# Mixing tables with four channels innermost, in an image transformer on one core

## The chip, the cores and the metric

The kernel runs on one core of one Trainium2 chip. The metric is the device time of one execution in microseconds (us), lower is better. TensorE, VectorE (DVE in the profile), ScalarE (ACT), GpSimd (POOL) and the sync engine (SP), which here issues all transfers, run programs of their own and meet at semaphores.

## The reference

64 images of 3 x 196 x 196 are cut into 14 x 14 patches, which give 196 tokens of width 128, and a class token makes 197. Then come, each behind a layer normalisation and with a residual: an attention with a Gaussian kernel, a layer of 8 experts that choose their tokens, a gated layer that mixes tokens by a causal convolution, and a layer of 8 small experts of which each token takes two. The change touches the convolution and how its coefficients are made:

```python
pos = jnp.arange(0, n, dtype=x.dtype).reshape(n, 1)
hcf = pos @ Wp + bp
for W, bb in ((W1, b1), (W2, b2), (W3, b3)):
    hcf = jax.nn.relu(_srms(hcf)) @ W + bb
coef = jax.nn.relu(_srms(hcf)) @ Wz + bz          # n x 256 channels
decay = GAMMA ** jnp.arange(1, n, dtype=x.dtype)[None, :, None]
a = jnp.concatenate([zero, decay * posc, zero], axis=1)
out = irfft(rfft(v, 2 * n) * rfft(a, 2 * n))[:n]  # out[i] = sum over j <= i of a[i - j] v[j], per channel
```

All values are fp32. The coefficients depend on position and channel alone, not on the image.

## The kernel before

The work runs in five parts, one behind the other: `setup`, `embed_and_attend` (8 groups of 8 images), `experts`, `values_and_mix`, and `finish` (33 steps of 6 token positions). Tokens are kept in two halves of 99 positions (TP = 99, SP = 198).

**Coefficients.** They are made beside group 0 of `embed_and_attend`, in four rounds that are placed by hand into the orders of TensorE, VectorE, ScalarE and GpSimd. `coefficient_layer` with k = 3 multiplies by Wz with channels on partitions: two matmuls of 128 x 198 into the bank pL. `coefficient_out` (VectorE, lines 156 to 162) adds the bias and multiplies by the decay, into `apad`, which has 98 zeros ahead of each channel's 198 taps; VectorE wrote those zeros in `setup`. It is the last thing of group 0 in VectorE's order; behind it stands the statistics of group 1 (line 716). SP waits for it and stores `apad` in one transfer (line 354) into a table in DRAM, 256 rows of 296 values. Behind that in SP's order come the two stores of group 0 (lines 347 and 349) and the pixel loads of group 3 (line 80); the buffer of the first store is written again by VectorE's line 751 in group 1, which waits for that store.

**Mixing.** In `values_and_mix` the values of all images are first made and written to `mixer`, which lies as position, channel, and 4 x 64 for half and image. ScalarE's line 1598 writes there one image at a time, so that neighbouring elements that it writes are a channel, 1 KB, apart. Then the convolution runs over 64 units. A unit is four channels: CPU = 2 columns k of `mixer` in two halves h (channels u * 2 + k and 128 + u * 2 + k). For each channel a Toeplitz table is needed whose partition p starts at tap p of the padded row. It is read straight from DRAM with rows that overlap: `load(u, r)` (line 1458) issues two transfers, one for each h, each 99 partitions x 2 channels of 198 values, into slot r of `toeplitz`, a ring of RT = 8 units. A slot is loaded again when the matmuls of the unit in it are done (`mixed`). The first 8 units are loaded ahead, between the loads of the values.

TensorE waits for a unit's table and for its PSUM bank, and issues 8 matmuls (line 1529): for each k, q and h one of 99 x 64 values (the weights) against 99 x 198 (q = 0) or 99 x 99 (q = 1) of the table. h chooses the half of the array's columns that is used. The profile shows each of these fp32 matmuls as two records, so 16 a unit. ScalarE and VectorE copy the banks back to `mixer` in turns (line 1547). `finish` starts when all units are done. In the profile a tile is named by what the program calls it; line 1461 is the issue of the tables' loads, and `scratch_apad` is the table in DRAM.

## Time and profile before

| | us |
|---|---|
| three runs, median (lowest to highest) | 1602.61 (1601.52 to 1612.51) |
| the profiled execution, its own time | 1603.42 |
| its span in the trace | 1601.6 |
| mean granted TensorE clock | 0.929 of full |
| TensorE busy, share of the span | 1398.1, 87% |
| VectorE busy | 1072.2, 67% |
| ScalarE busy | 875.6, 55% |
| GpSimd busy | 680.9, 43% |

The span runs from the first to the last recorded instruction, the profiled execution's own time has the start and end around it. Times in the trace count from the span's start. One slice of the 40 is 40 us. A matmul that works is counted busy although matmuls overlap, so the sum of records divided by their count is more than their pace.

### The profile page before, as it was taken

The page shows a single profiled execution, that of the slowest core. Times are in us where ns is not written, and L with a number is a line of the kernel's source. Part 1 is how long each engine was busy: PE and PEld are TensorE (multiplying, and loading weights), DVE is VectorE, ACT ScalarE, POOL GpSimd, SP SyncE. Part 2 cuts the span into 40 slices and gives each one's busy share as a digit, 9 for nine tenths or more (in the row PEclk, how much of TensorE's full clock was granted, in tenths as well). Part 3 has the DMA queues.
Part 4 walks back from the last instruction along what each step waited for, and adds up shares of the span by engine and source line. Part 5 has one row for each costly group of instructions (what it writes and reads, how often), then busy time and mean ns, then how long its engine had stood idle before and what let it go on. Part 6 is the DMA issues. An engine that isn't in the chain of part 4 may idle for free. (4 is left out here: it accounts for less than half of the span.)

```text
span 1601.6 us, 30680 instructions
## 1 busy us (share of the span) xinstructions
PE 1398.1 (87%) x9020; PEld 1205.2 (75%) x9020; DVE 1072.2 (67%) x3930; ACT 875.6 (55%) x2030; POOL 680.9 (43%) x678
## 2 busy tenths in 40 slices
PE   2799989989983887888878869997999999999998
PEld 2698889888972565556665647775899999999997
DVE  0566675657564768989888777522677777777776
ACT  2467766756652466666667759611444444444443
POOL 0111221222023777887779320000555556555563
PEclk9899989989975899899999969998999999999999
DMA  5303321331015314222442134475111111111110
GB/s 171 133 1 142 132 88 49 132 133 41 0 42 162 114 37 113 75 71 79 113 112 62 52 103 119 133 239 157 28 41 44 44 42 37 39 44 44 42 37 15
DMA packets 171396, 130.62 MB, mean 82 GB/s; under 512 B 10326, under 2 KB 166277, under 8 KB 168629
## 3 DMA queue, kind: packets, MB, share of 16 engines
q1 hardware_dynamic: 171316, 129.70, 27.1%
q8 instruction: 33, 0.54, 0.1%
q14 instruction: 47, 0.38, 0.1%
HBM read 96.87 MB, written 32.81 MB: 81 GB/s over the span
## 5 line engine op out<-in xcount | busy, mean ns | idle before, releaser
L1805 PE MATMUL ps_f<-f_xnT_parts,l_wide 128*128 128x384 f32 x891 | 180.2, 346 | 1.6 <-DVE f_h L2031 1.6
L1793 POOL TENSOR_TENSOR f_lexp<-f_consts,f_lsub 128x24 f32<-128x24 f32 x33 | 137.8, 4175 | 91.4 <-DVE f_lsub L1981 91.4
L1048 POOL TENSOR_SCALAR selection<-wanted_tokens,token_of_row 99x392 fp32r<-99x392 f32 x120 | 154.2, 1299 | 6.7 <-DMA wanted_tokens<-scratch_slots 6.7
L1805 PEld LDWEIGHTS ps_f<-f_xnT_parts,l_wide 128*128 128x128 f32 x891 | 151.4, 188 | 1.8 <-issue 1.8
L433 PE MATMUL ps_tokens<-pixelsT,patch_wT 112*128 112x224 f32 (+1 forms) x560 | 138.0, 401 | 10.0 <-ACT pixelsT L565 6.1
L386 POOL TENSOR_TENSOR ln_var_eps<-ln_meanvar,ln_eps 99x4 f32<-99x4 f32 x64 | 13.2, 207 | 300.1 <-DVE ln_meanvar L721 298.9
L1107 PE MATMUL ps_e_ring<-expert_hidden,e_w 128*128 128x392 f32 x256 | 107.2, 546 | 32.4 <-ACT expert_hidden L1225 32.4
L433 PEld LDWEIGHTS ps_tokens<-pixelsT,patch_wT 112*128 112x128 f32 (+1 forms) x560 | 117.7, 218 | 15.5 <-ACT pixelsT L565 7.8
L1891 ACT ACTIVATE f_gate<-ps_f 128x384 f32<-128x384 f32 x132 | 65.0, 492 | 104.5 <-PE ps_f L1805 103.4
L1815 PE MATMUL ps_f<-l_down,f_hidden 128*128 128x128 f32 x792 | 110.2, 283 | 0.0
L1107 PEld LDWEIGHTS ps_e_ring<-expert_hidden,e_w 128*128 128x128 f32 x256 | 50.4, 204 | 78.4 <-ACT expert_hidden L1225 36.7
L1058 POOL TENSOR_TENSOR expert_rows_parts<-expert_rows,expert_rows_parts 98x512 fp32r<-98x512 f32 x64 | 82.0, 1284 | 61.6 <-ACT expert_rows_parts L1245 61.5
L1815 PEld LDWEIGHTS ps_f<-l_down,f_hidden 128*128 128x128 f32 x792 | 96.0, 192 | 4.0
L1124 PE MATMUL ps_e_ring<-expert_rows_parts,onehot 98*99 98x256 f32 x512 | 77.3, 296 | 22.6 <-issue 18.0
L1308 DVE TENSOR_SCALAR onehot<-token_iota,slot_idx 98x198 fp32r<-98x198 f32 x256 | 96.2, 427 | 0.0
L1100 PE MATMUL ps_e_hidden<-expert_in,e_w 128*128 128x392 f32 x256 | 93.5, 493 | 0.7 <-DVE expert_in L1341 0.7
L1124 PEld LDWEIGHTS ps_e_ring<-expert_rows_parts,onehot 98*99 98x99 f32 x512 | 67.6, 174 | 30.4 <-issue 23.5
L1225 ACT ACTIVATE expert_hidden<-ps_e_hidden,e_bias_cols 128x392 f32<-128x392 f32 x128 | 67.8, 581 | 37.1 <-PE ps_e_hidden L1100 37.0
L563 ACT COPY pixelsT<-ps_pixelsT 126x448 f32<-126x448 f32 x56 | 29.9, 534 | 105.0 <-PE ps_pixelsT L422 105.0
L1240 ACT ACTIVATE expert_rows<-ps_e_ring,slot_gate 98x128 f32<-98x128 f32 x256 | 73.2, 368 | 19.3 <-PE ps_e_ring L1115 11.9
L1529 PE MATMUL ps_v<-toeplitz,mixer_values 99*64 99x198 f32 (+1 forms) x1024 | 75.8, 295 | 6.9 <-DMA toeplitz<-scratch_apad 2.9
L1137 PE MATMUL ps_e_ring<-selection,xn_parts 99*128 99x392 f32 x256 | 72.8, 422 | 10.1 <-POOL selection L1048 8.3
(209 smaller groups left out, 3563.7 us busy)
## 6 DMA issues: line engine op xcount, KB each, us to landing
pixels<-in_x SPq DMA_DIRECT2D x24, 1200.5 KB
toeplitz<-scratch_apad SPq DMA_DIRECT2D x128, 153.1 KB
wanted_tokens<-scratch_slots SPq DMA_DIRECT2D x16, 606.4 KB
scratch_h<-front_rows SPq DMA_DIRECT2D x8, 792.0 KB
scratch_xn<-xn SPq DMA_DIRECT2D x8, 792.0 KB
xn_rows<-scratch_xn SPq DMA_DIRECT2D x8, 792.0 KB
h_rows<-scratch_h SPq DMA_DIRECT2D x8, 792.0 KB
front_rows<-scratch_xs SPq DMA_DIRECT2D x16, 396.0 KB
```

Of the source, the lines that this page charges most:

```text
L433: x = nc.tensor.matmul(pO[:, 0:2 * ROWS], wT[0:n * PX, c, :], xT[0:n * PX, jp % 2, c, :], start=c == 0, stop=c == len(CH) - 1)
L1048: x = nc.gpsimd.tensor_scalar(sel[:, b, q, :], wanted[:, b // HALF, b % HALF, :], tc[:, q:q + 1], None, ALU.is_equal)
L1058: nc.gpsimd.tensor_tensor(vp[:, b % 2, :, 1, :], vr_[:, b % 2, :, :], vp[:, b % 2, :, 0, :].bitcast(F32), ALU.subtract).then_inc(vlr, 1)
L1100: x = nc.tensor.matmul(hid[2 * (e % 2) + c][:, 0:GI * KTOP], w1[:, e, c * D:(c + 1) * D], ex[:, e, :, :].rearrange("p b k -> p (b k)"), st ...
L1107: x = nc.tensor.matmul(slot(f"out{e}")[:, 0:GI * KTOP], w2[:, e, c, :], hm[:, e % 2, c, :], start=c == 0, stop=c == 1)
L1124: x = nc.tensor.matmul(slot(f"spread{b}")[0:TP, q * 2 * D:(q + 1) * 2 * D], hot[:, b, j, q * TP:(q + 1) * TP], vp[:, b % 2, j, :, :].rearr ...
L1240: x = nc.scalar.activation(vr_[:, b % 2, j, :], slot(f"rows{b}")[0:SLOT2, j * D:(j + 1) * D], ACT.Copy, scale=slot_gate[:, bass.ds(c, 1)])
L1308: x = nc.vector.tensor_scalar(hot[:, b, j, :], tok[:, :], slot_idx[:, c:c + 1], None, ALU.is_equal)
L1529: x = nc.tensor.matmul(o, mixer[0:TP, u * CPU + k, (2 * q + h) * B:(2 * q + h + 1) * B], toep[:, r, h, k, 0:SP - q * TP], start=q == 0, st ...
L1793: nc.gpsimd.tensor_tensor(lexp[:, :, :].rearrange("p j e -> p (j e)"), cons[:, 2, :], lsub[:, :, :].rearrange("p j e -> p (j e)"), ALU.pow ...
L1805: x = nc.tensor.matmul(psum(s)[:, 0:COL], w["wide"][:, a, c], xnp[:, b, :], start=p == 0, stop=p == 2)
L1815: x = nc.tensor.matmul(psum("down")[:, j * D:(j + 1) * D], gu[:, i, j * D:(j + 1) * D], w["down"][:, i, :], start=False, stop=i == NC1 - 1 ...
```

## The change

The table in DRAM is laid out anew: for each unit u of four channels, the padded position n, and innermost the four channels (h, k). A partition's row of a unit is then one run of 198 x 4 values, 3168 bytes, and one transfer brings the unit. In SBUF the slot is [198, 2, 2], so TensorE's moving operand takes every fourth value, at a step of 16 bytes. To make such a table, the last layer of the coefficients is turned (positions on partitions: 99 x 256 twice), the bias is a row that is broadcast, the decay a column, and VectorE first adds the bias in the new order and then multiplies by the decay. The store becomes two transfers, one for each half of the positions, in runs of 16 bytes, and a third for the zeros. SP waits for the three of them where it waited for one, at the end of the part.

```diff
--- before.py
+++ after.py
@@ -86,10 +86,10 @@
 def coefficient_buffers(m):
 
     return {
-        "w3": m.sb("coef_w", [D, 3, D]), "wz": m.sb("coef_wz", [D, 2 * D]), "rows": m.sb("coef_rows", [TP, 5, D]), "bz": m.sb("coef_bz", [D, 2]),
-        "decay": m.sb("decay", [D, SP]), "half": m.sb("one_half", [TP, 2]), "posi": m.sb("posi", [TP, 2], I32), "posf": m.sb("posf", [TP, 2]),
+        "w3": m.sb("coef_w", [D, 3, D]), "wz": m.sb("coef_wz", [D, 2 * D]), "rows": m.sb("coef_rows", [TP, 5, D]), "bz": m.sb("coef_bz", [TP, 2 * D]),
+        "decay": m.sb("decay", [TP, 2]), "half": m.sb("one_half", [TP, 2]), "posi": m.sb("posi", [TP, 2], I32), "posf": m.sb("posf", [TP, 2]),
         "hc": m.sb("hc", [TP, 2, D]), "hn": m.sb("hn", [TP, 2, D]), "ss": m.sb("hc_ss", [TP, 2]),
-        "hT": m.sb("hT", [D, SP]), "apad": m.sb("apad", [D, 2, TP - 1 + SP]),
+        "hT": m.sb("hT", [D, SP]), "taps": m.sb("taps", [TP, 2, D // CPU, 2, CPU]), "zero": m.sb("taps_before", [D // CPU, (TP - 1) * 2 * CPU]),
         **{n: m.sem(f"coef_{n}") for n in ("loads", "iota", "steps", "root", "turned", "copied", "mm", "stored")},
     }
 
@@ -99,9 +99,9 @@
     for i in range(3):
         sp.dma_start(co["w3"][:, i, :], t[f"L1_attn_W{i + 1}"]).then_inc(co["loads"], 16)
     sp.dma_start(co["wz"][:, :], t["L1_attn_Wz"]).then_inc(co["loads"], 16)
+    sp.dma_start(co["bz"][:, :], t["L1_attn_bz"].rearrange("(a p) -> a p", a=1).broadcast_to([TP, 2 * D])).then_inc(co["loads"], 16)
     for i in range(2):
-        sp.dma_start(co["bz"][:, i:i + 1], t["L1_attn_bz"][i * D:(i + 1) * D].rearrange("(p a) -> p a", a=1)).then_inc(co["loads"], 16)
-    sp.dma_start(co["decay"][:, :], t["decay"].broadcast_to([D, SP])).then_inc(co["loads"], 16)
+        sp.dma_start(co["decay"][:, i:i + 1], t["decay"][:, i * TP:(i + 1) * TP].rearrange("a p -> p a")).then_inc(co["loads"], 16)
     for i, n in enumerate(("Wp", "bp", "b1", "b2", "b3")):
         v = t["L1_attn_" + n]
         v = v if n == "Wp" else v.rearrange("(a p) -> a p", a=1)
@@ -156,9 +156,15 @@
 def coefficient_out(nc, v, co, pmm):
 
     v.wait_ge(co["mm"], 4)
+    taps = lambda i: co["taps"][:, i, :, :, :].rearrange("p u h k -> p h u k")
+    three = lambda x: x.rearrange("p (h u k) -> p h u k", h=2, k=CPU)
     for i in range(2):
-        nc.vector.scalar_tensor_tensor(out=co["apad"][:, i, TP - 1:TP - 1 + SP], in0=pmm[:, i * SP:(i + 1) * SP], scalar=co["bz"][:, i:i + 1],
-                                       in1=co["decay"][:, :], op0=ALU.add, op1=ALU.mult).then_inc(co["steps"], 1)
+        x = nc.vector.tensor_tensor(taps(i), three(pmm[0:TP, i * 2 * D:(i + 1) * 2 * D]), three(co["bz"][:, :]), ALU.add)
+    x.then_inc(co["steps"], 1)
+    v.wait_ge(co["steps"], COEF_STEPS * 4 + 1)
+    for i in range(2):
+        x = nc.vector.tensor_scalar(co["taps"][:, i, :, :, :], co["taps"][:, i, :, :, :], co["decay"][:, i:i + 1], None, ALU.mult)
+    x.then_inc(co["steps"], 1)
     v.wait_ge(co["steps"], COEF_STEPS * 4 + 2)
 
 
@@ -185,7 +191,7 @@
         if k < 3:
             x = nc.tensor.matmul(p[0:TP, i * D:(i + 1) * D], co["hT"][:, i * TP:(i + 1) * TP], co["w3"][:, k, :], start=True, stop=True)
         else:
-            x = nc.tensor.matmul(p[:, i * SP:(i + 1) * SP], co["wz"][:, i * D:(i + 1) * D], co["hT"][:, :], start=True, stop=True)
+            x = nc.tensor.matmul(p[0:TP, i * 2 * D:(i + 1) * 2 * D], co["hT"][:, i * TP:(i + 1) * TP], co["wz"][:, :], start=True, stop=True)
     x.then_inc(co["mm"], 1)
 
 
@@ -245,7 +251,7 @@
 
             @block.vector
             def _(v):
-                nc.vector.memset(co["apad"][:, :, :], 0.0)
+                nc.vector.memset(co["zero"][:, :], 0.0)
 
 
 def embed_and_attend(nc, m, t, keep, pixels, co, front):
@@ -351,7 +357,11 @@
                 sp.wait_ge(cutr, JP)
                 load_pixels(sp, t, pixels, 2, 0)
                 sp.wait_ge(co["steps"], COEF_STEPS * 4 + 2)
-                sp.dma_start(t["apad"].rearrange("(a p) n -> p a n", p=D), co["apad"][:, :, :]).then_inc(co["stored"], 16)
+                four, width = 2 * CPU, (TP - 1 + SP) * 2 * CPU
+                for i in range(2):
+                    dst = bass.AP(t["apad"].tensor, (TP - 1 + i * TP) * four, [[four, TP], [width, D // CPU], [1, four]])
+                    sp.dma_start(dst, co["taps"][:, i, :, :, :].rearrange("p u h k -> p u (h k)")).then_inc(co["stored"], 16)
+                sp.dma_start(bass.AP(t["apad"].tensor, 0, [[width, D // CPU], [1, (TP - 1) * four]]), co["zero"][:, :]).then_inc(co["stored"], 16)
                 store(0)
                 sp.wait_ge(cutr, JP + JP)
                 load_pixels(sp, t, pixels, 3, 1)
@@ -365,7 +375,7 @@
                 store(6)
                 store(7)
                 sp.wait_ge(stored, 32 * NG + 32)
-                sp.wait_ge(co["stored"], 16)
+                sp.wait_ge(co["stored"], 48)
 
             @block.gpsimd
             def _(pool):
@@ -1441,7 +1451,7 @@
         xsT = l.sb("v_xsT", [D, nb, SP])
         pre = l.sb("v_pre", [TP, nb, 2, 2 * D])
         warm = l.sb("v_silu_warm", [D, 1])
-        toep = l.sb("toeplitz", [TP, RT, 2, CPU, SP])
+        toep = l.sb("toeplitz", [TP, RT, SP, 2, CPU])
         pT = [l.ps(f"ps_v_T{i}", [D, 512]) for i in range(nb)]
         pV = [l.ps(f"ps_v{i}", [D, 512]) for i in range(nb)]
         ident, w_in = keep["ident"], w["in"]
@@ -1456,9 +1466,8 @@
                 ap = t["apad"]
 
                 def load(u, r):
-                    for h in range(2):
-                        src = bass.AP(ap.tensor, u * (CPU * width) + h * D * width, [[1, TP], [width, CPU], [1, SP]])
-                        sp.dma_start(toep[:, r, h, :, :], src).then_inc(tin[r], 16)
+                    src = bass.AP(ap.tensor, u * (2 * CPU * width), [[2 * CPU, TP], [1, SP * 2 * CPU]])
+                    sp.dma_start(toep[:, r, :, :, :].rearrange("p n h k -> p (n h k)"), src).then_inc(tin[r], 16)
 
                 for i, n in enumerate(("gate", "up")):
                     sp.dma_start(raw[:, i * E1 * F1:(i + 1) * E1 * F1].rearrange("d (e h) -> d e h", h=F1), t["L1_ffn_W_" + n].rearrange("e d h -> d e h")).then_inc(raw_in, 16)
@@ -1520,14 +1529,14 @@
                 pe.wait_ge(prer, B + nb)
                 for u in range(nu):
                     r = u % RT
-                    pe.wait_ge(tin[r], 32 * (u // RT) + 32)
+                    pe.wait_ge(tin[r], 16 * (u // RT) + 16)
                     pe.wait_ge((outa, outd)[u % 2], u // 2 + 1)
                     for k in range(CPU):
                         for q in range(2):
                             for h in range(2):
                                 o = pV[r % 4][h * B:(h + 1) * B, k * SP + q * TP:(k + 1) * SP]
                                 x = nc.tensor.matmul(o, mixer[0:TP, u * CPU + k, (2 * q + h) * B:(2 * q + h + 1) * B],
-                                                     toep[:, r, h, k, 0:SP - q * TP], start=q == 0, stop=q == 1, skip_group_check=True)
+                                                     toep[:, r, 0:SP - q * TP, h, k], start=q == 0, stop=q == 1, skip_group_check=True)
                     x.then_inc(mixed, 1)
 
             def turned_(eng, copy, sem, it, b):
```

## Rows read from the trace of the kernel before

**Rows 1.** the page, busy time of TensorE and the 40 slices of DMA

```profile
PE 1398.1 (87%) x9020; PEld 1205.2 (75%) x9020; DVE 1072.2 (67%) x3930; ACT 875.6 (55%) x2030; POOL 680.9 (43%) x678
...
DMA  5303321331015314222442134475111111111110
GB/s 171 133 1 142 132 88 49 132 133 41 0 42 162 114 37 113 75 71 79 113 112 62 52 103 119 133 239 157 28 41 44 44 42 37 39 44 44 42 37 15
```

**Rows 2.** busy time in stretches of 12 us of the mixing stage

```profile
1034.00:1046.00 12.00, 10.91 (x150) 8.49 (x146) 2.86 (x5) 1.96 (x4) 0.00 (x0) 1.00 0.76 231
...
1082.00:1094.00 12.00, 11.11 (x152) 8.64 (x150) 2.30 (x5) 2.46 (x5) 0.00 (x0) 1.00 0.77 241
```

**Rows 3.** the tiles toeplitz and ps_v; first and last start in us

```profile
L1529 PE MATMUL ps_v<-toeplitz,mixer_values x1024: 247/288/383, 1023.9 to 1104.5; 99*64 99x99 f32 x86, 99*64 99x198 f32 x85
L1461 SPq DMA_DIRECT2D toeplitz<-scratch_apad x128: 292/372/1681, 954.9 to 1098.0; - x128
...
  DMA toeplitz<-scratch_apad: 16.2, 56
...
L1547 DVE COPY mixer_values<-ps_v x32: 570/572/572, 1026.4 to 1104.9; 128x396 f32 x32
```

**Rows 4.** groups of instructions by form, 1022 to 1106 us

```profile
L1529 PE MATMUL ps_v<-toeplitz,mixer_values 99*64 99x198 f32 x512 | 67.3, 342 | 6.9 <-DMA toeplitz<-scratch_apad 2.9 <-ACT mixer_values L1598 1.9
...
L1547 DVE COPY mixer_values<-ps_v 128x396 f32 x32 | 18.3, 572 | 64.4 <-PE ps_v L1529 64.4
L1547 ACT COPY mixer_values<-ps_v 128x396 f32 x32 | 15.7, 490 | 64.5 <-PE ps_v L1529 64.5
```

**Rows 5.** the timeline of the stage's start; start, length, engine

```profile
1023.94 11.33 PE L1529 MATMUL ps_v<-toeplitz,mixer_values 99*64 99x198 f32 x176 [1.88 <-ACT mixer_values L1598]
...
1035.68 0.56 PE L1529 MATMUL ps_v<-toeplitz,mixer_values 99*64 99x198 f32 x4 [0.41 <-DMA toeplitz<-scratch_apad]
```

**Rows 6.** DMA queues, 1036 to 1100 us

```profile
DMA packets 20321, 15.34 MB, mean 240 GB/s; under 512 B 1070, under 2 KB 20315, under 8 KB 20315
...
q1 hardware_dynamic: 20315, 15.25, 76.0%
```

**Rows 7.** DMA queues, 30 to 60 us: packets, MB, share

```profile
q1 hardware_dynamic: 485, 4.97, 40.6%
```

**Rows 8.** groups of ScalarE by form, whole span

```profile
L1240 ACT ACTIVATE expert_rows<-ps_e_ring,slot_gate 98x128 f32<-98x128 f32 x256 | 73.2, 368 | 19.3 <-PE ps_e_ring L1115 11.9 <-POOL expert_rows_parts L1058 7.1
...
L575 ACT COPY pixels_cut<-pixels 112x1176 f32<-112x1176 f32 x56 | 66.5, 1189 | 0.3 <-PEq L203 0.3
...
L1598 ACT ACTIVATE mixer_values<-v_pre 99x512 f32 x48 | 52.1, 1101 | 2.1 <-DVE v_pre L1560 2.1
...
L1245 ACT CAST expert_rows_parts<-expert_rows 98x512 fp32r<-98x512 f32 x64 | 39.7, 620 | 19.7 <-PE ps_e_ring L1124 18.5
...
L1216 ACT ACTIVATE expert_out<-ps_e_ring,e_bias_cols 128x392 f32<-128x392 f32 x64 | 37.6, 588 | 9.7 <-PE ps_e_ring L1107 9.7
```

**Rows 9.** groups of VectorE by form, whole span

```profile
L697 DVE TENSOR_TENSOR tokensT<-ps_tokens,posT 128x112 f32<-128x112 f32 x112 | 33.4, 344 | 59.4 <-PE ps_tokens L433 59.1
...
L1349 DVE TENSOR_TENSOR h_rows<-ps_e_ring,h_rows 99x256 f32<-99x256 f32 x64 | 27.2, 425 | 2.2
...
L132 DVE TENSOR_TENSOR hc<-ps_logits,coef_rows 99x128 f32<-99x128 f32 x6 | 1.4, 281 | 0.0
```

**Rows 10.** the timeline around the coefficients' output

```profile
118.88 0.72 DVE L160 SCALAR_TENSOR_TENSOR apad<-ps_logits,coef_bz,decay 128x198 f32<-128x198 f32 x2
...
119.95 0.87 DVE L716 BATCH_NORM_STATS2 ln_stats<-h 99x6 f32<-99x128 f32 x4 [0.35 <-DVE apad L160]
120.10 0.42 SPq L347 DMA_DIRECT2D scratch_h<-front_rows  x1
...
124.66 0.92 PE L453 MATMUL ps_ring<-ident,xn 99*128 99x99 f32 x4 [3.10 <-ACT xn1T L600]
```

**Rows 11.** VectorE's timeline at the next group's residual

```profile
160.49 1.13 DVE L751 SCALAR_TENSOR_TENSOR front_rows<-ps_ring,row_inv,h 99x128 f32<-99x128 f32 x4
```

## Prediction

> **What bounds the kernel now.** I read the page first: TensorE is busy for 87% of the span, and the one stretch in which DMA is busy beyond its usual share is the stage this change is about, the mixing stage from 1023.9 to about 1105 us [rows 1]. So I took that stage apart. Its stretches of 12 us show TensorE busy some 11 of 12 us at full granted clock and DMA at a share of 0.76 to 0.77 with 231 to 241 GB/s, unchanged over five stretches of which the first and the last are shown [rows 2]: the reader is to see two resources that are both nearly full. The waits tell which one ends last: the copies out of PSUM wait for TensorE, 64 us each, and TensorE's weight loads and matmuls wait 56 times for a Toeplitz table, 16.2 us in all [rows 3, 4]. The timeline shows the pace without that wait: 176 matmul records, which at 16 a unit is 11 units, in 11.33 us, 1.03 us a unit, and only then the first wait for a transfer [rows 5]. Over the whole stage the first matmul starts at 1023.9 and the last copy at 1104.9 us, 81 us for 64 units, 1.27 us each [rows 3]. From 1036 to 1100 us the queue lands 96 transfers, two a unit, so 48 units in 64 us, 1.33 by count of issues, or 1.28 by bytes (15.25 MB at 0.3136 MB a unit is 48.6 units, with 0.10 MB of instructions beside them) [rows 6]. So the stage is bound by its transfers, with TensorE only a fifth behind: a faster transfer can give at most 64 x (1.27 - 1.03) = 15 us, 1% of the whole.
>
> **The transfers.** Their number falls from two a unit to one and their packets from 396 of 792 bytes to 99 of 3168; the bytes stay. The price of a packet comes from two rows: 20315 packets of 751 bytes on average take a 76.0% share of 16 engines for 64 us, 38.3 ns each [rows 6], and 485 packets of 10.2 KB in the pixel loads take 40.6% for 30 us, 402 ns each [rows 7]. A line through both gives 9.5 ns a packet and 0.0383 ns a byte. A unit is now 396 packets and 22 completions (the 1070 packets under 512 B are 11 for each of the 96 transfers [rows 6]), 418 x 9.5 + 313600 x 0.0383 = 16.0 us of engine time; afterwards 99 and 11, 110 x 9.5 + 12.0 = 13.05 us. Eleven engines carry it before and after, since the outer dimension stays 99. The pace falls by 0.816, from 1.28 to 1.05 us. Its bounds: no gain at all (1.28), if what limits is the bytes read and not the packets; and 0.99 us, if packets cost nothing (12.0 of 16.0, times 1.28, is 0.96, and TensorE's 1.03 hides the rest). I take 1.05, as it is the line through two rows. Issuing is no bound: one transfer takes 0.37 us to issue in the median [rows 3], and there will be half as many.
>
> **TensorE's reads.** The 512 matmuls of the stage (1024 records, two for each matmul) now read rows of 198 or 99 neighbouring fp32 values. Afterwards every value is 16 bytes from the next. No matmul of this kernel reads with a step today, so this is the unknown that decides. A unit is 8 matmuls in two halves of the array that work side by side, each with 2 x 2 x (198 + 99) = 1188 columns of records in 1.03 us: 0.87 ns a column. Lower bound: the step is free. Upper bound from the nearest rows, which are of other engines. ScalarE writes the mixer values with every element 1 KB from the next: 99x512 takes 1101 ns, against 620 ns for a cast of 98x512 side by side, so 0.94 ns more an element, on top of the 0.83 ns that 392 elements less 128 show ((588 - 368)/264) [rows 8]. VectorE adds the positions with an inner step of 14 elements (56 bytes), read and written: 112 elements take 344 ns, where 128 side by side take 281 (line 132); at (425 - 281)/128 = 1.1 ns an element 112 would take 264, so the step costs 80 ns, 0.7 ns an element [rows 9]. Both engines stand at 1.8 ns for an element that has a stretch of memory to itself, twice what their neighbouring elements cost. ScalarE also cuts pixels in runs of 14 elements: 1176 in 1189 ns, no dearer than 0.84 ns each less the start [rows 8]: what costs is not the jump but the lonely element. TensorE's 0.87 ns a column is the same pace as those engines' contiguous one, so an access that takes twice the time would show in full. I take a doubling: 1188 x 1.73 = 2.06 us a unit.
>
> The Trainium skill bears on this twice. "Advanced Engine Details and Errata", section SBUF Cachelines, says that SBUF is fetched in lines of 16 bytes and that at least two hits in a line are needed to hide the fetch; by that each of the new reads, one hit a line, would pay, and the sum would be the doubling above. "SBUF — State Buffer", Door 1, states the same and then puts the free step at 4 fp32 elements, which is just this layout; by that the sum would be the free read, which is the first rival. The rows of the two other engines are all that this trace has on it, and they do not reach the case of exactly 16 bytes.
>
> **Sum of the stage.** With 2.06 us a unit TensorE takes 132 us instead of 81: +51 us. The transfers at 1.05 us then hide wholly under it, so their gain of 64 x 0.22 counts for nothing; what is late next after TensorE is nothing, since the copies (572 and 490 ns a unit, in turns [rows 4]) keep waiting for it.
>
> **The coefficient chain.** TensorE's last layer grows from 2 x 198 to 2 x 256 columns: 116 columns, 2 records each, at 0.87 ns is 0.2 us. VectorE's two operations of 0.72 us in all [rows 10] become four with a wait between: two additions of 99x256 out of PSUM at about 425 ns [rows 9] and two multiplications of about the same, some 1.7 us, so +1.0 us. Queued behind them are the statistics of line 716, which start at 119.95; TensorE has idle time of 3.1 us near there that waits for ScalarE [rows 10], so the delay costs between 0 and 1.2 us; I take 1. The larger add's output goes in pairs of elements and might cost up to 0.7 ns an element more, 0.36 us, in the same bounds. The table's store changes from one transfer of 256 packets to two of 99 x 64 = 6336 packets of 16 bytes and one of 64 packets of zeros. Per engine (11) the 12672 packets are 1152, which at 9.5 ns (the line's price of a packet) are 11 us and at 38.3 ns 44 us. Queued behind on the same queue are both stores of group 0 and the pixels of group 3. VectorE needs the first store back at 160.5 us [rows 11], 40 us after its issue at 120.1 [rows 10], and that store itself needs some 4 us; so 11 us are covered, and only the upper end leaks 44 - 36 = 8 us, if none of the other idle time takes it up. I take 0. The pixels are wanted still later. The memset is smaller and runs before any work; the same number of loads comes in at the start (one bias row broadcast for two columns, two decay columns of 4-byte packets for one broadcast) and their first reader comes in VectorE's program only after all tokens of group 0; I take 0 for these.
>
> **The time.** The profiled execution took 1603.4 us (span 1601.6, and 1.8 us around it), 0.8 above the median of 1602.6. 1603.4 + 51 + 1 = 1655.4, less 0.8: 1654.6; 1654 us for the median.
>
> **Rivals.** (1) The step of 16 bytes is free. Then TensorE's 1.03 us and the transfers' 1.05 us meet: the stage takes 64 x 1.05 + 2 = 69 us instead of 81, the total is 1602.6 - 12 + 1 = 1592 us (1588 with TensorE alone as the bound, 1604 if the transfers gain nothing). For it speaks that TensorE's operand path is not the path of the other two [rows 8, 9], and that the bound of this stage really is the transfer; against it that its pace per fp32 element is the same as theirs. (2) A partly hidden fetch: a lonely element costs more than one column's time but less than two, say 1.2 ns a column: 1.43 us a unit, 91 us, so +10 + 1, 1614 us; this spreads over 1600 to 1640 us. It decides from 1.05 us a unit up, where TensorE passes the transfers. (3) More than a doubling: at ScalarE's dearer price (0.87 + 0.94 = 1.8 ns) a unit takes 2.15 us, and if the two halves of the array, whose values will lie beside each other, get in each other's way, up to four times 1.03, 4.1 us, the stage 138 to 262 us, the total 1660 to 1785 us. Nothing in the trace shows two streams with steps at once. (4) The change does not do what it says: the transfers stay at 1.28 us though their runs are longer, as 11 engines at 240 GB/s might be at a limit of bytes. Against it the pixel loads move 25.5 bytes a nanosecond an engine (10248 / 402) and the tables 19.6 (751 / 38.3). With free reads this gives 1604; with doubled reads it changes nothing.
>
> **Chances and range.** Doubling 0.40 (1640 to 1660 us); free reads 0.36, with (4) inside it at 0.04; partly hidden 0.13; more than a doubling 0.11. One per cent, about what this kernel's runs can tell from no change (they spread from 1601.5 to 1612.5), is 16 us. Free reads gain 11 us in the likeliest form, within 1%, and reach 15 at most, so faster by more gets 0.04; within 1% gets 0.32 and a third of the partly hidden case, 0.37; slower gets 0.59. The range runs from 1588, the low end of free reads, to 1668, and leaves out some 0.1 above. The likeliest case's own range is 1640 to 1660.
>
> **What would show it.** Right: matmul records of the stage near 600 ns for 198 columns where they are 342 [rows 4], the copies' pace at about 2 us, no wait for the tables, DMA share of the stage at half or less, TensorE busy throughout. Rival 1: records unchanged, a pace near 1.05 us, DMA share still above 0.7, GB/s near 295. The transfer's step is right if a unit's 110 packets take some 13 us of engine time (about 125 ns for a data packet). The coefficient step is right if stretches around 120 to 165 us keep their times within 1 us; a wait of VectorE's line 751 group for a store at 160 us would show the store's small packets as dear. I would be wrong in size if a lonely element costs TensorE another multiple than it costs the other engines, and in sign if it costs nothing.

## Result

The changed kernel takes 1663.88 us in the median of 4 runs (1657.63 to 1677.03), the kernel before 1606.91 us (4 runs, 1601.52 to 1612.51): a ratio of 1.0365, 95% interval 1.0288 to 1.0442. It is slower by 57 us. Its profiled execution took 1662.5 us, with a span of 1660.7 us.

The page of the changed kernel, the rows that answer to [rows 1]:

```profile
PE 1458.9 (88%) x9020; PEld 1230.5 (74%) x9020; DVE 1071.4 (65%) x3932; ACT 875.1 (53%) x2030; POOL 681.3 (41%) x678
...
DMA  5207331231116121333222433443111111111111
GB/s 175 119 3 135 130 122 47 89 128 40 39 51 200 51 75 34 109 108 96 65 56 59 116 122 101 147 151 108 40 43 43 43 43 43 43 41 38 40 38 19
```

TensorE is busy for 60.8 us more with the same number of records. The two slices in which DMA stood at 7 and 5, with 239 and 157 GB/s, have become three at 4, 4 and 3, with 108 to 151 GB/s (a slice is now 41.5 us).

Stretches of 12 us of the mixing stage, as in [rows 2] (busy times of PE, PEld, DVE, ACT, POOL, then the granted clock, DMA share, GB/s):

```profile
1046.00:1058.00 12.00, 12.00 (x94) 7.36 (x92) 1.71 (x3) 1.47 (x3) 0.00 (x0) 1.00 0.44 149
...
1130.00:1142.00 12.00, 12.00 (x92) 7.10 (x90) 1.71 (x3) 0.98 (x2) 0.00 (x0) 1.00 0.46 155
```

TensorE never idles, at full granted clock, and gets 94 records done where it got some 151. The tile views of toeplitz and ps_v, as in [rows 3]:

```profile
L1538 PE MATMUL ps_v<-toeplitz,mixer_values x1024: 354/447/547, 1029.2 to 1164.9; 99*64 99x99 f32 x86, 99*64 99x198 f32 x85
L1470 SPq DMA_DIRECT2D toeplitz<-scratch_apad x64: 296/297/543, 960.1 to 1148.4; - x64
...
L1556 DVE COPY mixer_values<-ps_v x32: 570/571/572, 1033.8 to 1165.4; 128x396 f32 x32
```

From the first matmul to the last copy the stage takes 136.2 us where it took 81, 2.13 us a unit. No row of either view names a wait for the tables any more. The groups by form, as in [rows 4]:

```profile
L1538 PE MATMUL ps_v<-toeplitz,mixer_values 99*64 99x198 f32 x512 | 113.8, 531 | 1.9 <-ACT mixer_values L1607 1.9
...
L1556 DVE COPY mixer_values<-ps_v 128x396 f32 x32 | 18.3, 571 | 119.7 <-PE ps_v L1538 119.7
L1556 ACT COPY mixer_values<-ps_v 128x396 f32 x32 | 15.7, 489 | 119.0 <-PE ps_v L1538 119.0
```

A record of 198 columns is 531 ns where it was 342. (Records overlap, so they lengthen by less than the pace does.) So 55 of the 59 us by which the span grew stand in this stage. The stage starts 5.3 us later, 1029.2 for 1023.9. That lies within the scatter of the kernels below: those that run the same instructions up to there start it at 1016.5, 1026.7, 1028.0 and 1029.2 (the changed program and three with other reads), and those with the program of before at 1016.9 to 1032.0. An effect of a microsecond or two cannot be told in it. After the stage the changed kernel is 1.4 us shorter.

The coefficients' part, the timeline that answers to [rows 10] and [rows 11]:

```profile
119.21 0.72 DVE L162 TENSOR_TENSOR taps<-ps_logits,coef_bz 99x256 f32<-99x256 f32 x2
...
119.97 0.62 DVE L166 TENSOR_SCALAR taps<-taps,decay 99x256 f32<-99x256 f32 x2
...
120.61 6.41 SPq L363 DMA_DIRECT2D scratch_apad<-taps  x2
120.94 0.87 DVE L726 BATCH_NORM_STATS2 ln_stats<-h 99x6 f32<-99x128 f32 x4 [0.35 <-DVE taps L166]
...
125.19 0.92 PE L463 MATMUL ps_ring<-ident,xn 99*128 99x99 f32 x4 [3.10 <-ACT xn1T L610]
...
127.06 10.94 SPq L364 DMA_DIRECT2D scratch_apad<-taps_before  x1
```

```profile
161.03 1.13 DVE L761 SCALAR_TENSOR_TENSOR front_rows<-ps_ring,row_inv,h 99x128 f32<-99x128 f32 x4
```

The statistics start 1.0 us later (the additions themselves start 0.3 later), TensorE's next transposes 0.5 us later, and the residual of group 1 at 161.0 instead of 160.5. The DMA queue from 120 to 140 us shows the store's 12672 small packets:

```profile
DMA packets 12878, 0.39 MB, mean 19 GB/s; under 512 B 12706, under 2 KB 12874, under 8 KB 12874
...
q1 hardware_dynamic: 12874, 0.35, 104.7%
```

SP got its next transfer, the first store of group 0, out at 138.0 instead of 120.1, 18 us later, and the row at 161 us, which needs it, names no wait.

### The profile page after: what moved, and what is told of

It is laid out like the page before. It is cut to its first block and busy times, and to the rows that moved or that the text cites. A ratio compares the mean times of both kernels' runs of the same rounds, so it can differ in the third digit from the quotient of the medians.

```text
span 1660.7 us, 30508 instructions
## 1 busy us (share of the span) xinstructions
PE 1458.9 (88%) x9020; PEld 1230.5 (74%) x9020; DVE 1071.4 (65%) x3932; ACT 875.1 (53%) x2030; POOL 681.3 (41%) x678
## 5 line engine op out<-in xcount | busy, mean ns | idle before, releaser
L1538 PE MATMUL ps_v<-toeplitz,mixer_values 99*64 99x198 f32 (+1 forms) x1024 | 136.0, 444 | 1.9 <-ACT mixer_values L1607 1.9
L1538 PEld LDWEIGHTS ps_v<-toeplitz,mixer_values 99*64 99x64 f32 x1024 | 82.7, 156 | 55.3 <-issue 47.8
L1068 POOL TENSOR_TENSOR expert_rows_parts<-expert_rows,expert_rows_parts 98x512 fp32r<-98x512 f32 x64 | 82.4, 1291 | 71.5 <-ACT expert_rows_parts L1255 71.5
L1134 PE MATMUL ps_e_ring<-expert_rows_parts,onehot 98*99 98x256 f32 x512 | 82.0, 308 | 22.8 <-issue 20.0
L1556 DVE COPY mixer_values<-ps_v 128x396 f32 x32 | 18.3, 571 | 119.7 <-PE ps_v L1538 119.7
L1134 PEld LDWEIGHTS ps_e_ring<-expert_rows_parts,onehot 98*99 98x99 f32 x512 | 72.6, 185 | 30.5 <-issue 25.9
```

Of the source, the lines that this page charges most:

```text
L1068: nc.gpsimd.tensor_tensor(vp[:, b % 2, :, 1, :], vr_[:, b % 2, :, :], vp[:, b % 2, :, 0, :].bitcast(F32), ALU.subtract).then_inc(vlr, 1)
L1134: x = nc.tensor.matmul(slot(f"spread{b}")[0:TP, q * 2 * D:(q + 1) * 2 * D], hot[:, b, j, q * TP:(q + 1) * TP], vp[:, b % 2, j, :, :].rearr ...
L1538: x = nc.tensor.matmul(o, mixer[0:TP, u * CPU + k, (2 * q + h) * B:(2 * q + h + 1) * B], toep[:, r, 0:SP - q * TP, h, k], start=q == 0, st ...
```

## Experiments

"Stage" is from the first matmul of the mixing stage to the start of its last copy, as above. Kernels named b_ are the kernel before with an edit, those named a_ the changed one. The totals are single runs beside the median of one or several runs of the kernel before on the same chip, except where an interval is given. Single totals can't be told apart below some 15 us, since the kernel before itself spreads over 1596.5 to 1615.3; the stage's length is what is compared.

| kernel | stage us | us a unit | total us | before us |
|---|---|---|---|---|
| before / changed | 81.0 / 136.2 | 1.27 / 2.13 | 1606.9 / 1663.9 | |
| b_step2 | 80.8 | 1.26 | 1603.6 | 1603.2 |
| b_step3 | 103.9 | 1.62 | 1626.4 | 1603.2 |
| b_step4 | 136.3 | 2.13 | 1657.0 | 1603.2 |
| b_step8 | 138.3 | 2.16 | 1663.2 | 1606.7 |
| a_contig | 73.9 | 1.15 | 1588.0 | 1603.2 |
| a_halves_apart / b_halves_apart | 139.3 / 82.4 | 2.18 / 1.29 | 1664.6 / 1610.8 | 1606.7 |
| b_whole_array / a_whole_array | 137.9 / 142.1 | 2.15 / 2.22 | 1652.6 / 1668.2 | 1603.8 |
| b_96_and_3 | 85.1 | 1.33 | 1611.4, ratio 1.0034 (1.0004 to 1.0064) | 1606.7 |
| b_256_steps | 80.2 | 1.25 | 1604.6 | 1603.8 |
| c_pairs | 75.1 | 1.17 | 1594.3, ratio 0.9936 (0.9913 to 0.9959) | 1603.8 |

**The step alone, at four sizes.** My theory: an element that is alone in 16 bytes costs TensorE double. The edit to the kernel before (STEP is 2, 3 or 4 values of 4 bytes, START a place in the same slot; only the matmul's moving operand is shown):

```diff
-toep[:, r, h, k, 0:SP - q * TP]
+toep[:, r, :, :, :].rearrange("p h k n -> p (h k n)")[:, START:START + STEP * (SP - q * TP - 1) + 1:STEP]
```

> The kernel before with its own tables and transfers, in which every matmul of the mixing stage reads its 198 or 99 columns at a step of 8 bytes from the same slot (the products are therefore of other taps). Theory (an element costs TensorE double when it is alone in 16 bytes): two elements still share 16 bytes, so 1.03 us a unit without waits, the stage stays at 81 us bound by the transfers, matmul records of 198 columns near 342 ns. Rival (the cost grows with the step, whatever is shared): about a third of the full penalty, 1.4 us a unit, stage near 90 us. Rival (the new shape of the transfers slows TensorE's reads, not the step): 81 us, as before.

> The same at a step of 12 bytes (again other taps are multiplied). Theory (alone in 16 bytes costs double): of four elements two share 16 bytes or none does, three stretches of 16 bytes for four elements; between 1.5 and 2.1 us a unit, stage 97 to 136 us. Rival (cost grows with the step): two thirds of the penalty, 1.76 us a unit, stage near 113 us. Rival (only 16 bytes and more costs): 1.03 us a unit, stage 81 us. Rival (the transfers' shape): 81 us.

> The kernel before with its own tables and transfers (396 packets of 792 bytes a unit), matmuls of the mixing stage reading at a step of 16 bytes (other taps are multiplied). Theory (the step alone costs): 2.13 us a unit as in the changed kernel, stage 136 us, total near 1603 + 55 = 1658 us. Rival (the longer runs of the transfers, or the coefficients' part, cost it): stage 81 us, total near 1603 us.

The stretch from 1046 to 1058 us of b_step2, b_step3 and b_step4, in this order:

```profile
1046.00:1058.00 12.00, 11.77 (x150) 8.74 (x148) 2.85 (x5) 2.02 (x5) 0.00 (x0) 1.00 0.75 234
```

```profile
1046.00:1058.00 12.00, 12.00 (x123) 11.18 (x121) 2.28 (x4) 1.96 (x4) 0.00 (x0) 1.00 0.71 203
```

```profile
1046.00:1058.00 12.00, 12.00 (x94) 7.29 (x92) 1.14 (x2) 1.47 (x3) 0.00 (x0) 1.00 0.54 147
```

The step of 16 bytes on the old transfers gives the changed kernel's 2.13 us a unit and its 94 records, with none of the other edits in it: the new transfers and the coefficients cost nothing in this stage. A step of 8 bytes leaves the stage at 81 us, but only because the transfers bound it. TensorE's own pace shows in the first 192 records (12 units) of two kernels below, before the first wait for a table: a_contig, with neighbouring elements, and c_pairs, with a step of 8 bytes, in this order:

```profile
1016.53 12.34 PE L1538 MATMUL ps_v<-toeplitz,mixer_values 99*64 99x198 f32 x192 [1.88 <-ACT mixer_values L1607]
```

```profile
1022.55 13.04 PE L1537 MATMUL ps_v<-toeplitz,mixer_values 99*64 99x198 f32 x192 [1.88 <-ACT mixer_values L1606]
```

That is 1.03 us a unit against 1.09: a step of 8 bytes costs TensorE some 6%, 0.91 ns a column instead of 0.87. At 12 bytes a column costs 1623 / 1188 = 1.37 ns, at 16 bytes 2130 / 1188 = 1.79 ns. At 12 bytes three pieces of 16 bytes serve four columns, and 0.75 x 1.79 is 1.34; at 8 bytes half a piece gives 0.90, just above TensorE's own 0.87 and near the 0.91 measured. The rival of a cost that grows with the step itself had a third of the penalty at 8 bytes, 1.4 us a unit. To see whether the step counts beyond 16 bytes, the same with 32:

```diff
-toep[:, r, h, k, 0:SP - q * TP]
+toep[:, r, :, :, :].rearrange("p h k n -> p (h k n)").rearrange("p (n a b) -> p b a n", a=2, b=4)[:, 2 * h + k, 0:2 - q, :]
```

> The kernel before with its tables and transfers, matmuls of the mixing stage reading at a step of 32 bytes, 99 columns at a time (other taps are multiplied). By what steps of 4, 8, 12 and 16 bytes have shown, a unit costs 1.79 ns for each stretch of 16 bytes that a column row touches and 0.87 ns for each column, whichever is more. Theory (a fetch of 16 bytes is the unit of cost): one stretch a column as at 16 bytes, 2.13 us a unit, stage 136 us. Rival (the cost grows with the step): near twice the penalty, 3.2 us a unit, stage over 200 us.

It gave 2.16 us a unit: one piece a column, whether the next one lies beside it or not. The bill is 1.8 ns for each piece of 16 bytes.

**One read or two at once.** The two halves of the array read at the same time. Does each read pay, or do they get in each other's way?

```diff
-                    for k in range(CPU):
-                        for q in range(2):
-                            for h in range(2):
+                    for h in range(2):
+                        for k in range(CPU):
+                            for q in range(2):
```

> The changed kernel with the matmuls of a unit in another order: all of one half of the array's columns, then all of the other, so that the two halves hardly work side by side. Theory A (each half's read pays double by itself): nearly 2 x 2.13 = 4.2 us a unit, stage near 270 us, total near 1795 us. Theory B (the two halves share the memory's accesses, and that is what doubled it): a half alone reads at 0.87 ns a column, so 2.0 to 2.13 us a unit as now, stage 130 to 136 us.

> The kernel before in that same order of matmuls, reading neighbouring elements. It shows what the order alone costs: if the halves work side by side today, 2 x 1.03 = 2.0 us a unit, stage near 130 us, total near 1652 us; if they do not, no change. Theory A wants the changed kernel in this order at twice this time, theory B at the same time as this.

Neither kernel did what the edit was for: with neighbouring elements the unit went from 1.27 to 1.29 us only, where 2.0 were expected of halves that take turns. In b_halves_apart TensorE got 274 records, 17 units, done in its first 20.3 us, so the halves still overlap in this order, and the pair decides nothing. The next pair uses the whole array for one read, 4 matmuls of 99 x 128 weights a unit (the output, the weights and the loop, cut out of the matmul):

```diff
...
-                            for h in range(2):
-o = pV[r % 4][h * B:(h + 1) * B, k * SP + q * TP:(k + 1) * SP]
-mixer[0:TP, u * CPU + k, (2 * q + h) * B:(2 * q + h + 1) * B]
+o = pV[r % 4][:, k * SP + q * TP:(k + 1) * SP]
+mixer[0:TP, u * CPU + k, 2 * q * B:(2 * q + 2) * B]      # and h = 0 in the moving operand
```

> The kernel before with 4 matmuls a unit of 99 x 128 weights over the whole array instead of 8 of 99 x 64 in halves; all columns are multiplied with the table of the first half, so half of the channels get other taps. Only one row of values is read at a time. If the halves work side by side today, a unit still has 1188 columns of records and takes TensorE 1.03 us, and the stage stays near 81 us, bound by the transfers, which are unchanged.

> The changed kernel in the same way: one row of values at a time, at a step of 16 bytes. Theory A (a lonely element costs any single read 1.79 ns): 1188 x 1.79 = 2.13 us a unit, stage 136 us, as in the changed kernel. Theory B (two reads at once share the memory's accesses, and this is what made it double): one read alone runs at 0.87 ns, 1.03 us a unit, and the transfers bound, stage 68 to 75 us.

The stages were long in both, for a reason nobody had foreseen: the granted clock. b_whole_array, neighbouring elements, just before it fell, and the 132 us at the lower level:

```profile
1016.90:1018.70 1.80, 1.80 (x13) 1.80 (x14) 0.00 (x0) 0.34 (x1) 0.00 (x0) 0.99 0.00 0
...
1020.00:1152.00 132.00, 132.00 (x488) 132.00 (x487) 17.72 (x31) 14.74 (x30) 0.00 (x0) 0.50 0.49 133
```

a_whole_array, the step of 16 bytes, in the same way:

```profile
1026.70:1029.90 3.20, 3.18 (x12) 2.35 (x13) 0.00 (x0) 0.49 (x1) 0.00 (x0) 1.00 0.00 0
...
1032.00:1164.00 132.00, 132.00 (x478) 124.90 (x478) 16.57 (x29) 14.72 (x30) 0.00 (x0) 0.50 0.38 131
```

The reader is to see two pairs. In the first microseconds, at full clock, a record (148.5 columns on average) takes 1.80/13 = 138 ns with neighbouring elements and 3.2/12 = 267 ns with the step, 0.93 and 1.80 ns a column. So one read alone pays the full price, and theory B falls, on 12 records. The first of the pair also bears out that the halves work side by side elsewhere: a unit's 8 records take 1.11 us with the whole array and 1.03 with twice as many records in halves. At the clock's lower level, 1.2 GHz, the two take 132/488 and 132/478 us a record, 1.82 and 1.86 ns a column: the piece costs nearly the same time as at full clock, TensorE itself now needs as long, and the step adds 2%. So the price is one in nanoseconds and not a multiple of TensorE's pace, and to within 2% the larger of the two counts.

**What the transfers would have given.** The changed kernel, reading 198 neighbouring elements of its slot:

```diff
-toep[:, r, 0:SP - q * TP, h, k]
+toep[:, r, :, :, :].rearrange("p n h k -> p (n h k)")[:, (h * CPU + k) * SP:(h * CPU + k) * SP + SP - q * TP]
```

> The changed kernel with its transfers and its table, in which the matmuls read 198 or 99 neighbouring elements of the slot instead of every fourth (other taps are multiplied). Theory (the step alone costs, and the longer packets would have helped): TensorE's 1.03 us and the transfers' 1.05 us a unit meet, the stage takes 66 to 69 us, total near 1603 - 13 = 1590 us, few or no waits for a table. Rival (the transfers' new shape slows the reads): stage near 136 us. Rival (bytes limit the transfers, packets do not): stage 81 us, total near 1603 us.

The start of TensorE's second run of records, which follows the 12 units at 1.03 us shown above, and the stretch from 1054 to 1066 us:

```profile
1029.86 20.47 PE L1538 MATMUL ps_v<-toeplitz,mixer_values 99*64 99x198 f32 x275 [0.98 <-DMA toeplitz<-scratch_apad]
```

```profile
1054.00:1066.00 12.00, 12.00 (x168) 9.70 (x164) 2.94 (x6) 2.45 (x5) 0.00 (x0) 1.00 0.72 271
```

The stage falls by 7 us to 73.9, not by 12 to 15. TensorE runs at 1.03 us a unit while the tables are ahead of it and at 20.47/17.2 = 1.19 after its first wait for one; 271 GB/s are 1.16 us a unit. So the transfers are still the bound, though the stage's idle time that names a table is only 3.6 us: records overlap, and short waits vanish under them. The long packets do help, and less than the line had it. The other 8 us by which this single run is below its neighbour lie outside the stage, nearly all ahead of it: it starts at 1016.5, the low end of the scatter named above. Two tries at what limits the queue, first by engines. The slots of the ring now hold two units each, so a table is asked for and waited for by pairs of units (the loop and the waits are not shown):

```diff
-sp.dma_start(toep[:, r, h, :, :], src)                      # 99 partitions x 2 channels, per h
+for a, n in ((0, 96), (96, TP - 96)):                       # 96 and 3 partitions x 4 channels, per h
+    src = bass.AP(ap.tensor, u * (2 * CPU * width) + h * D * width + a, [[1, n], [width, 2 * CPU], [1, SP]])
+    sp.dma_start(toep[a:a + n, r, h, :, :], src)
...
```

> The kernel before, reading neighbouring elements, with the tables of two units in one slot and each loaded by transfers of 96 and of 3 partitions instead of 99, two transfers a unit as before. Theory (the stage was bound by transfers that only 11 of 16 engines carried, since 99 divides by 11): 96 goes over 16 engines, so 24 packets an engine a unit at 35.5 ns, 0.85 us, and 28 on those that also carry the 3, 0.99 us; TensorE's 1.03 us bounds, the stage takes 66 to 69 us, total 12 to 15 us below the kernel before, ratio 0.991 to 0.993. Rival (the bytes out of memory bound it, 245 GB/s whatever the engines): stage 81 us, ratio 1.000. Rival (four issues in a row for every two units hold SP up or a slot comes free too late): waits for tables stay, stage 75 to 85 us.

Two stretches:

```profile
1046.00:1058.00 12.00, 9.25 (x137) 7.70 (x134) 2.28 (x4) 1.96 (x4) 0.00 (x0) 1.00 1.08 237
1058.00:1070.00 12.00, 9.52 (x140) 7.91 (x138) 2.29 (x4) 2.31 (x5) 0.00 (x0) 1.00 0.94 228
```

The share of the engines rose from 0.77 to 0.94 and above, and the rate came to 228 and 237 GB/s, no more than before: more engines work, each packet takes longer, and the stage is 4 us longer. So it is not the engines' number that bounds the rate. The 4 us themselves are not explained by that: the other rival, waits that come from issuing and freeing slots by pairs, had 75 to 85 us for the stage and was not tested apart. Then by where packets start:

```diff
-src = bass.AP(ap.tensor, u * (CPU * width) + h * D * width, [[1, TP], [width, CPU], [1, SP]])
+src = bass.AP(ap.tensor, u * 64 + h * 2 * 8192, [[64, TP], [8192, CPU], [1, SP]])
```

> The kernel before with transfers of the same shape, 396 packets of 792 bytes a unit, whose rows start 256 bytes apart and on multiples of 256 bytes, where they start 4 bytes apart (other taps are multiplied). The longer runs gained less than the line through two kinds of packets said (1.16 us a unit, not 1.05), and 16 engines gained nothing. Theory (what limits is where the packets start: 4 bytes apart they share and straddle pieces of memory): the transfers' pace falls below 1.15 us a unit, rate over 270 GB/s, stage 66 to 74 us. Rival (the packets' number and size alone): 1.28 us a unit, 240 GB/s, stage 81 us.

```profile
1058.00:1070.00 12.00, 11.22 (x150) 8.52 (x146) 2.86 (x5) 1.97 (x4) 0.00 (x0) 1.00 0.77 241
```

241 GB/s, as before: rows that start 4 bytes apart are not it either. With the same eleven engines packets of 792, 1584 and 3168 bytes gave 241, 265 and 271 GB/s (1584 is the next kernel), so the number of packets matters, by less than the prediction's line says. What the limit is stays open.

**A version that beats both.** The step of 8 bytes costs less than the transfers hide, and runs twice as long as in the kernel before can be had with it: pairs innermost instead of fours. The main lines, against the changed kernel (the zeros' buffer and the unrolled loop of the loads are left out):

```diff
-toep = l.sb("toeplitz", [TP, RT, SP, 2, CPU])
+toep = l.sb("toeplitz", [TP, RT, 2, SP, CPU])
-src = bass.AP(ap.tensor, u * (2 * CPU * width), [[2 * CPU, TP], [1, SP * 2 * CPU]])
+src = bass.AP(ap.tensor, u * (2 * CPU * width), [[CPU, TP], [CPU * width, 2], [1, SP * CPU]])
-toep[:, r, 0:SP - q * TP, h, k]
+toep[:, r, h, 0:SP - q * TP, k]
+dst = bass.AP(t["apad"].tensor, (TP - 1 + i * TP) * CPU, [[CPU, TP], [width, D], [1, CPU]])   # stores, now behind load_pixels(3)
...
```

> A table with the two channels k innermost and the half h outside: one transfer a unit in 198 runs of 1584 bytes, read at a step of 8 bytes, and the store of the coefficients put behind the pixels of group 3. It computes what the reference does. By the step of 8 bytes TensorE stays at 1.03 us a unit; the transfers' pace lies between the 1.27 of runs of 792 and the 1.16 of runs of 3168 bytes, near 1.20: stage 75 to 78 us against 81, total 3 to 6 us below the kernel before, ratio 0.997. Rival (reads at 8 bytes cost once the transfers let TensorE run faster): stage over 80 us. Rival (its 25344 packets of 8 bytes for the table hold the stores of group 1 up): VectorE waits at 165 to 215 us, up to 20 us lost, ratio 1.01.

```profile
1054.00:1066.00 12.00, 12.00 (x166) 9.53 (x164) 2.86 (x5) 2.46 (x6) 0.00 (x0) 1.00 0.74 265
```

The stage is 75.1 us, within what was expected. The ratio is 0.9936 (0.9913 to 0.9959), 10 us, clear of the noise though under 1%, and more than the 3 to 6 us expected. Between the two profiled executions the spans differ by 8.9 us: 5.9 in the stage, 1.3 ahead of it and 1.7 behind it. The last two are small beside the scatter of single executions and have no cause shown. The store of the table, in this timeline of its queue, is the costliest part of it:

```profile
129.47 32.62 SPq L366 DMA_DIRECT2D scratch_apad<-taps  x2
162.13 20.30 SPq L367 DMA_DIRECT2D scratch_apad<-taps_before  x1
182.48 0.37 SPq L353 DMA_DIRECT2D scratch_h<-front_rows  x1
```

It holds SP for 53 us and puts the first store of group 1 off from 170 to 182 us, without a loss that the total shows. Of its own rival, a price for the step of 8 bytes once the transfers let TensorE run faster, the first 192 records above show 6%; at 1.09 us a unit it stays below the transfers' 1.17.

## Why the prediction was right, and where its terms were off

**What bounds the kernel.** Right: faster transfers alone, a_contig, shorten the stage by 7 us of the 15 that were the most there was to gain.

**TensorE's reads.** Right in place and in kind, by b_step4, which holds nothing but the step: an element that is alone in 16 bytes costs TensorE more, and that decides the stage. The size was off in one step. The prediction read 1.8 ns off two other engines, and then took a doubling of TensorE's 0.87 instead, 1.73 ns. Measured are 1.79, and a_whole_array at the lower clock shows that the price is a time and not a multiple. That is +55 us for the stage instead of +51, and it is the low end that the prediction gave its third rival from ScalarE's price (1.8 ns, 2.15 us a unit, a total of 1660). The total of 1663.9 lies inside the stated range but above the likeliest case's own, 1640 to 1660. The reading of the rows was looser than it sounds: for ScalarE 1.8 ns is twice its neighbouring 0.83, but for VectorE it is 1.1 + 0.7, 1.6 times, and both rows differ from the new read in more than the step (a write at 1 KB, a read and a write at 56 bytes). That TensorE's price came out at the same 1.8 ns is in part luck; no run here says why the three agree. The sign that was named, records of 198 columns near 600 ns, came out at 531, as records overlap; the copies' pace of some 2 us was right.

The two rules of the Trainium skill can now be weighed. "Advanced Engine Details and Errata", section SBUF Cachelines, wants two hits in a line of 16 bytes: with two hits TensorE runs within 6% of its full pace (1.09 us a unit in c_pairs against 1.03), b_step4 with one takes 2.13, and b_step3 lies between. "SBUF — State Buffer", Door 1, puts the free step at 4 fp32 elements: b_step4 reads at just that step and pays 55 us, so for this matmul the measurement decides against it; 2 elements are nearly free.

**The transfers.** This term was mis-sized too: 1.05 us a unit was forecast, 1.16 is what a_contig measured. A unit's engine time was close: a share of 0.72 of 16 engines for 1.16 us is 13.4 us, forecast 13.05. What failed is the step from engine time to pace, the factor 0.816 taken on 1.28 us. It supposes that the packets overlap afterwards as before; but the short packets kept 0.76 x 16 = 12.2 engines' time going, more than the eleven engines, as packets on one engine overlap, and the long ones only 0.72 x 16 = 11.5. 13.4 / 11.5 is 1.16. In the changed kernel this lies hidden, as forecast; there a unit's packets take 0.44 x 16 x 2.13 = 15 us of engine time, where 13 was the sign named. Two small slips of the working changed nothing: by its own line a data packet takes 131 ns and not 125, and a lower bound of 0.99 us follows neither from its 0.96 nor from TensorE's 1.03.

**The coefficients.** The two additions took 0.72 us and the multiplications 0.62, with the gaps 1.4 us against 0.72 before; that is 0.7 us more where 1.0 was forecast. The statistics started 1.0 us later, because the additions also began 0.3 later, and TensorE lost some 0.5 us of the 1 that was put down. The store held SP from 120.6 to 138.0 us, 17 us, inside the bounds of 11 to 44; in the 20 us of the view a packet took 1.047 x 16 x 20 / 12874 us = 26 ns, between the 9.5 and 38.3 that made the bounds. VectorE's row at 161.0 names no wait for it.

**The rivals.** The free step (1592 us) comes nearest to being true at half the step, in c_pairs (1594.3). A price between one and two columns' time is what 12 bytes cost, 1.37 ns. Of "more than a doubling" the low end, ScalarE's price, is what was measured; its other part, two reads that get in each other's way, is refuted twice: the two reads of the changed kernel take 1.79 ns a column and not up to 3.5, and one read alone, a_whole_array at full clock, takes as much. That the transfers do not get faster was wrong by 7 us of stage.

**The total.** 1654 was forecast and 1663.9 measured: 4 us of the gap are the price of a column, 4 to 5 the median of the kernel before itself, which was 1602.6 on its first three runs and 1606.9 with the fourth. The last 1 to 2 us are less than these runs can tell.

## What to carry to other kernels

Before a layout is turned so that a transfer gets longer runs, price the reads that it leaves behind: a matmul that takes a column of fp32 per 0.87 ns needs two of them in each 16 bytes of its moving operand. Count the pieces of 16 bytes and multiply by 1.8 ns; if that exceeds TensorE's own time it is the new bound. Two values innermost is then the widest interleave to use for fp32, at 6% of TensorE's time if nothing else hides it. And a gain in engine time of a queue is a gain in its pace only if the packets overlap as much as before.

## What the runs showed that was not expected

- The granted clock in the mixing stage went with how the array is filled. With 99 x 64 weights in halves it was 1.00 in the stretches read, in the kernel before and in the changed one; in the two kernels with 99 x 128 weights it fell to 0.50, 1.2 GHz, 1.8 us after the stage's first matmul in b_whole_array (1016.9 to 1018.7) and 3.2 us after it in a_whole_array, and stayed there, with TensorE busy 132 of 132 us. Why is open: nothing else was varied to find it.
- At that level a step of 16 bytes costs 2% (1.86 ns a column against 1.82).
- A 99-partition transfer on eleven engines and a 96-partition one on sixteen move the same tables at 241 and at 228 to 237 GB/s.
- Issuing the store in runs of 16 bytes (0.2 MB, with 0.2 MB of zeros behind it) held SP for 17 us, that in runs of 8 bytes for 53 us.
